# Token statistics of the local layers' MLP: products on 32 rows in column quarters, copied to all rows by transfers

**Profiler page.** The page is one execution under the profiler, slowest core; times in us unless marked ns, Lnnn a source line. Parts: engine busy times, 40 slices in busy tenths (PEclk is TensorE's granted clock), DMA queues, the critical chain, the costliest instruction groups (busy, mean ns, idle before and its releaser), DMA issues.

```text
span 6533.1 us, 129746 instructions
## 1 busy us (share of the span) xinstructions
PE 5913.1 (91%) x51745; PEld 3255.2 (50%) x51745; DVE 4335.4 (66%) x7178; ACT 3443.6 (53%) x5560; POOL 2269.2 (35%) x1589
## 2 busy tenths in 40 slices
PE   7999888999777678998689999999999999999998
PEld 3555554445432224765445555555555555555554
DVE  4656433444278884333778888888878888888885
ACT  3444325666344443434556666666665666666664
POOL 0111101222034442000055555555555555555553
PEclk9999978999778888998899999999999999999998
DMA  5555301222100000000011111111111111111111
GB/s 138 115 116 118 88 0 39 51 50 52 43 5 0 0 0 1 1 0 1 24 33 31 39 43 36 34 47 36 32 43 40 34 40 40 34 37 45 38 36 26
DMA packets 278322, 259.09 MB, mean 40 GB/s; under 512 B 36469, under 2 KB 268950, under 8 KB 277526
## 3 DMA queue, kind: packets, MB, share of 16 engines
q1 hardware_dynamic: 277750, 251.14, 16.6%
HBM read 30.82 MB, written 2.10 MB: 5 GB/s over the span
## 4 chain that ended last, share of the span: by engine, by line
PE 38%; DVE 4%; issue 3%; POOL 3%; ACT 2%; DMA 0%; POOLq 0%; SPq 0%; DVEq 0%; ACTq 0%
PE banks L2222 8%; PE banks L2257 6%; PE banks L2292 5%; PE banks L2277 5%; PE banks L2235 4%; PE banks L2309 3%; PE banks L2331 2%; PE banks L2281 2%; DVE local_probs L2527 2%; PE banks L2242 2%; POOL local_rot L2621 1%; ACT local_probs L2423 1%; POOL local_ssum L2613 1%; DVE local_gate L2552 1%; PE banks L2305 1%
## 5 line engine op out<-in xcount | busy, mean ns | idle before, releaser
L2613 POOL TENSOR_TENSOR local_ssum<-local_sq 128x512 f32<-128x512 f32 x384 | 695.0, 1810 | 2140.9 <-ACT local_sq L2401 2140.7
L2621 POOL TENSOR_TENSOR local_rot<-local_rot,local_inv_all 128x512 f32<-128x512 f32 x768 | 958.8, 1281 | 90.5 <-DMA local_inv_all<-local_inv 90.1
L2222 PE MATMUL banks<-local_y,local_Wqkv 128*128 128x512 f32 x1536 | 821.1, 616 | 64.3 <-ACT local_sq L2401 61.5
L2423 ACT ACTIVATE local_probs<-local_probs,local_npeak 128x1152 f32<-128x1152 f32 x384 | 482.7, 1257 | 353.8 <-DVE local_probs L2527 353.8
L2527 DVE TENSOR_TENSOR local_probs<-banks,band 128x576 f32<-128x576 f32 x768 | 546.2, 753 | 183.4 <-PE banks L2257 178.1
L2507 DVE TENSOR_TENSOR local_rot<-banks,local_rotary_scaled 128x512 f32<-128x512 f32 x768 | 525.8, 685 | 190.0 <-PE banks L2222 184.1
L2401 ACT ACTIVATE local_sq<-banks 128x512 f32<-128x512 f32 x768 | 459.6, 598 | 242.7 <-DVE local_sin L2508 236.0
L2417 ACT COPY local_v<-banks 128x512 f32<-128x512 f32 x384 | 225.3, 587 | 594.7 <-PE banks L2235 594.2
L2514 DVE TENSOR_TENSOR local_rot<-local_rot,local_sin 128x1024 f32<-128x1024 f32 x384 | 502.5, 1308 | 41.1 <-DVE local_sin L2508 1.4
L2257 PEld LDWEIGHTS banks<-local_rot 32*128 32x128 f32 x12288 | 415.4, 185 | 225.1 <-issue 206.2
L2508 DVE TENSOR_TENSOR local_sin<-banks,local_rotary_scaled 128x512 f32<-128x512 f32 x768 | 522.6, 681 | 0.0
(11 more groups left out here) (401 smaller groups left out, 10636.1 us busy)
## 6 DMA issues: line engine op xcount, KB each, us to landing
local_inv_all<-local_inv SPq DMA_DIRECT2D x768, 128.0 KB, 2.7
favor_half_norm_all<-favor_half_norm SPq DMA_DIRECT2D x512, 128.0 KB, 3.0
cosine_inv_all<-cosine_inv SPq DMA_DIRECT2D x256, 128.0 KB, 2.6
favor_rden<-favor_inv SPq DMA_DIRECT2D x256, 64.0 KB, 2.1
local_Wqkv<-in_L_ffn_Wqkv_quads SPq DMA_DIRECT2D x36, 256.0 KB, 2.9
local_Wo<-in_L_ffn_Wo_quads SPq DMA_DIRECT2D x6, 512.0 KB, 4.1
experts_w_W<-in_L_ffn_W SPq DMA_DIRECT2D x1, 2048.0 KB
out<-x SPq DMA_DIRECT2D x8, 256.0 KB, 2.3
```

Source lines behind the costliest of these rows:

```text
L2222: pe.matmul(seqs(banks[:, QK_BANK, :]), Wqkv[:, at:at + P], y_group(g), start=True, stop=True).then_inc(qk_projected, 1)
L2423: act.activation(a, a, ACT.Exp, bias=npeak[:, layer:layer + 1], scale=SCALE).then_inc(exped, 1)
L2613: pool.tensor_tensor(ssum[:, n % 2, m, :], sq[:, 0, :], sq[:, 1, :], ALU.add).then_inc(square_summed, 1)
L2621: pool.tensor_tensor(a, a, twice(inv_all[:, n % 2, m, of_seq(s)]), ALU.mult).then_inc(united, 1)
```

**Starting point.**

- median of three runs: 6543.52 us (6542.13 to 6544.08)
- the profiled execution: 6534.91 us, span 6533.1 us
- TensorE busy over the span: 5913.1 us (91%)
- TensorE busy, 3800 to 4600 us: 787.50 of 800 us
- VectorE, ScalarE, POOL busy, same stretch: 652.12, 505.45, 430.92 us
- granted TensorE clock, same stretch: 1.00
- starts of projections around a normalizing step: 4993.92, 4997.90, 5001.42, 5005.00, 5008.44, 5012.52 us
- last square of that step: 5000.32 to 5000.92 us
- first scores behind it: 5003.80 us

**Task.**

```python
def ffn_layer(x, g, bln, W1, b1, W2, b2):
    mu = x.mean(-1, keepdims=True)
    var = ((x - mu) ** 2).mean(-1, keepdims=True)
    xn = (x - mu) / jnp.sqrt(var + 1e-05) * g + bln
    hg = xn @ W1 + b1
    a, gate = jnp.split(hg, 2, -1)
    return a * jax.nn.gelu(gate, approximate=False) @ W2 + b2
for i in range(DEPTH):        # DEPTH = 6
    x = attn_layer(shift_tokens(x), Wqkv[i], q_scale[i], k_scale[i], Wo[i]) + x
    x = ffn_layer(shift_tokens(x), ln_g[i], ln_b[i], W1[i], b1[i], W2[i], b2[i]) + x
```

**Change tried.** The centering product on TensorE (`center_mlp`, a 128x128 matrix) and VectorE's copy of its result go. In their place four products with 32 columns of ones sum each quarter of 128 tokens into its own 32 rows of the bank; ScalarE takes the mean of 128x128 elements to `token_stat`, four transfers copy each block of 32 rows to all 128 rows, and POOL subtracts. The variance is done in the same quarters, its logarithm and exponential on 128x128 elements, and again four transfers spread the result. The mean is made in step 4G+7 behind the first scores; ScalarE's square of the centered rows moves from behind the second exponential of step 4G+8 to behind the first; POOL's scaling in step 4G+9 moves behind its first sum of squares. The constant `center` and its load go too.

```diff
-                def center_mlp(G):
-                    take_x(centered, G + 1)
+                def mean(G):
+                    take_x(mean_taken, G + 1)
                     pe.wait_ge(added, 2 * G + 2)
-                    pe.matmul(seqs(banks[:, X_BANK, :]), center[:], y_group(G % GROUPS), start=True, stop=True).then_inc(centering, 1)
+                    for c in range(GT):
+                        at = c % ST * P
+                        last = pe.matmul(banks[32 * c:32 * c + 32, X_BANK, 0:P], consts["ones"][:, 0:32],
+                                         y[:, 2 * (G % GROUPS) + c // ST, at:at + P], start=True, stop=True)
+                    last.then_inc(y_summed, 1)
 
                 def variance(G):
                     take_x(var_logged, G + 1)
                     pe.wait_ge(mlp_squared, G + 1)
-                    pe.matmul(banks[:, X_BANK, :], consts["ones"], msq[:], start=True, stop=True).then_inc(var_summed, 1)
+                    for c in range(GT):
+                        last = pe.matmul(banks[32 * c:32 * c + 32, X_BANK, 0:P], consts["ones"][:, 0:32], msq[:, c * P:(c + 1) * P],
+                                         start=True, stop=True)
+                    last.then_inc(var_summed, 1)
 
                 def wide(c, column, signal):
                     lo, m = MLP_CHUNKS[c]
...
                         norm(i - 1)
                     if (e := within(2 * (i - 2))) is not None:
                         score(e)
+                    if (G := mlp_at(i, 7)) is not None:
+                        mean(G)
                     if i < N:
                         project(4 * i + 1)
                     if (e := within(2 * (i - 3) + 1)) is not None:
...
                         project_out(G, 0)
                     if (G := mlp_at(i, 11)) is not None:
                         widen(G, 1)
-                    if (G := mlp_at(i, 8)) is not None:
-                        center_mlp(G)
                     if (G := mlp_at(i, 9)) is not None:
                         make_gate(G, 0)
                     if i < N:
...
                     a = probs[:, e % 3]
                     act.activation(a, a, ACT.Exp, bias=npeak[:, layer:layer + 1], scale=SCALE).then_inc(exped, 1)
 
+                def take_mean(G):
+                    act.wait_ge(y_summed, G + 1)
+                    if G:
+                        act.wait_ge(rstd_sent, 64 * G)
+                    act.activation(token_stat[:], banks[:, X_BANK, 0:P], ACT.Copy, scale=1.0 / D).then_inc(mean_taken, 1)
+
                 def square_mlp(G):
                     act.wait_ge(centered, G + 1)
                     act.activation(msq[:], yc[:], ACT.Square).then_inc(mlp_squared, 1)
 
                 def root(G):
                     act.wait_ge(var_summed, G + 1)
-                    act.activation(msq[:], banks[:, X_BANK, :], ACT.Ln, bias=eps[:], scale=1.0 / D).then_inc(var_logged, 1)
+                    act.wait_ge(mean_sent, 64 * (G + 1))
+                    act.activation(token_stat[:], banks[:, X_BANK, 0:P], ACT.Ln, bias=eps[:], scale=1.0 / D).then_inc(var_logged, 1)
                     act.wait_ge(var_logged, G + 1)
-                    act.activation(msq[:], msq[:], ACT.Exp, scale=-0.5).then_inc(rstd_done, 1)
+                    act.activation(token_stat[:], token_stat[:], ACT.Exp, scale=-0.5).then_inc(rstd_done, 1)
 
                 def make_z(G):
                     layer = G // GROUPS
...
                         invert_norm(i - 1)
                     if (e := within(2 * (i - 2))) is not None:
                         exp(e)
+                    if (G := mlp_at(i, 7)) is not None:
+                        take_mean(G)
+                    if (G := mlp_at(i, 8)) is not None:
+                        square_mlp(G)
                     if i < N:
                         square(4 * i + 1)
                     if (e := within(2 * (i - 3) + 1)) is not None:
...
                         square(4 * i + 2)
                     if (e := within(2 * (i - 2) + 1)) is not None:
                         exp(e)
-                    if (G := mlp_at(i, 8)) is not None:
-                        square_mlp(G)
                     if (G := mlp_at(i, 9)) is not None:
                         take_gate(G, 0)
                     if i < N:
...
                     dve.wait_ge(wo_done, G + 1)
                     for side, a in y_sides(G % GROUPS):
                         dve.tensor_tensor(a, a, seqs(banks[side, X_BANK, :]), ALU.add).then_inc(added, 1)
-
-                def take_centered(G):
-                    dve.wait_ge(centering, G + 1)
-                    dve.tensor_copy(yc[:], banks[:, X_BANK, :]).then_inc(centered, 1)
 
                 def hide(G, c):
                     m, layer = MLP_CHUNKS[c][1], G // GROUPS
...
                         mask(e)
                     if (G := mlp_at(i, 11)) is not None:
                         hide(G, 1)
-                    if (G := mlp_at(i, 8)) is not None:
-                        take_centered(G)
                     if i < N:
                         rotate_start(4 * i + 3)
                         rotate_end(2 * i + 1)
...
                     a = rot[:, (2 * n + m) % ROTATED, :, of_seq(s)]
                     pool.tensor_tensor(a, a, twice(inv_all[:, n % 2, m, of_seq(s)]), ALU.mult).then_inc(united, 1)
 
+                def center_mlp(G):
+                    pool.wait_ge(mean_sent, 64 * (G + 1))
+                    pool.tensor_tensor(seqs(yc[:]), y_group(G % GROUPS), seqs(yc[:]), ALU.subtract).then_inc(centered, 1)
+
                 def scale_mlp(G):
-                    pool.wait_ge(rstd_done, G + 1)
+                    pool.wait_ge(rstd_sent, 64 * (G + 1))
                     pool.tensor_tensor(yc[:], yc[:], msq[:], ALU.mult).then_inc(scaled, 1)
 
                 for i in range(LAST + 1):
+                    if i < N:
+                        sum_squares(2 * i)
                     if (G := mlp_at(i, 9)) is not None:
                         scale_mlp(G)
-                    if i < N:
-                        sum_squares(2 * i)
                     if 1 <= i <= N:
                         for s in range(GB):
                             for m in range(2):
                                 unite(i - 1, s, m)
                     if i < N:
                         sum_squares(2 * i + 1)
+                    if (G := mlp_at(i, 7)) is not None:
+                        center_mlp(G)
 
             @block.sync
             def _(sp):
...
                         rows_c = inv[32 * c:32 * c + 32, n % 2, :]
                         source = bass.AP(rows_c.tensor, rows_c.offset, [rows_c.ap[0], [0, 4], rows_c.ap[-1]])
                         sp.dma_start(inv_all[:, n % 2, c // 2, of_seq(c % 2)], source).then_inc(inv_sent[n % 2], 16)
+
+                def send_token_stat(into, sent):
+                    for c in range(GT):
+                        rows_c = token_stat[32 * c:32 * c + 32, :]
+                        source = bass.AP(rows_c.tensor, rows_c.offset, [rows_c.ap[0], [0, 4], rows_c.ap[-1]])
+                        sp.dma_start(into[:, c * P:(c + 1) * P], source).then_inc(sent, 16)
+
+                def send_mean(G):
+                    sp.wait_ge(mean_taken, G + 1)
+                    if G:
+                        sp.wait_ge(z_ready, G)
+                    send_token_stat(yc, mean_sent)
+
+                def send_rstd(G):
+                    sp.wait_ge(rstd_done, G + 1)
+                    send_token_stat(msq, rstd_sent)
...
+                    if (G := mlp_at(i, 7)) is not None:
+                        send_mean(G)
+                    if (G := mlp_at(i, 8)) is not None:
+                        send_rstd(G)
                     if (G := turn_at(i)) is not None:
                         store(G)
```

More of the change, by code:

```diff
@@ L2069, in local_layers @@
         ln_g, ln_b = sb("ln_g", [P, DEPTH]), sb("ln_b", [P, DEPTH])
-        center, heads = sb("center", [P, P]), sb("heads", [P, 32])
+        heads, token_stat = sb("heads", [P, 32]), sb("token_stat", [P, P])
         base, table = sb("rotary", [P, 2, 2, SEQ]), sb("rotary_scaled", [P, 2, 2, 2, SEQ])
@@ L2094, in local_layers @@
         inv_sent = signals(nc, ctx, "inv_sent_even inv_sent_odd")
-        mlp = (centering, centered, mlp_squared, var_summed, var_logged, rstd_done, scaled, z_ready, gated, gate_taken, gelu_done, widened, hidden,
+        mlp = (y_summed, mean_taken, mean_sent, centered, mlp_squared, var_summed, rstd_sent, var_logged, rstd_done, scaled, z_ready, gated, gate_taken, gelu_done, widened, hidden,
                mlp_out, joined, out_turned, out_added) = signals(
-            nc, ctx, "centering centered mlp_squared var_summed var_logged rstd_done scaled z_ready gated gate_taken gelu_done widened hidden "
+            nc, ctx, "y_summed mean_taken mean_sent centered mlp_squared var_summed rstd_sent var_logged rstd_done scaled z_ready gated gate_taken gelu_done widened hidden "
             "mlp_out joined out_turned out_added")
@@ L2138, in _ @@
```

(5 more changed lines are left out.)

**Forecast.** Bound by a loop: TensorE's projection, VectorE's two rotary products, ScalarE's square, next projection. Per group 1.0 us lost minus 0.35 saved (0.25 + 0.45 less the mean's 0.35) is 0.65, for 48 groups 31 us: 6574 us, range 6528 to 6602.

**Outcome.** The kernel now needs 0.57% more time.

The changed kernel takes 6581.03 us (median of four runs, 6575.9 to 6584.11) against 6543.8 us before: 37 us slower, ratio 1.0057 with a 95% interval of 1.0043 to 1.0071. The profiled execution took 6583.7 us.

What follows compares the result with a forecast made beforehand.

Steps and rivals of the forecast that it cites:

- a second path: Scaling step: the late affine step holds back the copy of v and the third square; next projection about 13.5 instead of 12.5.
- The late scaling: Step 4G+9: POOL's scaling behind its sum of squares ends near 11.5 instead of 4.3, delaying ScalarE's affine step; 1.0 us lost per group.
- Leaving out the centering product: Normalizing step, second half: without this product between two projections about 0.25 us is saved, as the square ends at 4997.61.
- the shorter variance: Normalizing step: four quarter-column products take about 0.35 us instead of 0.96; the following square allows about 0.45 us of that saving.
- The bound by the square: Local stage: saved TensorE time counts only where ScalarE's square is not already the later of the two.
- The mean: One step before normalizing, behind the first scores: its products cost 0.35 us, as TensorE has no room there.
- The transfers: The two transfers, of mean and reciprocal deviation, were said to have several microseconds of room.
- the way to the other side: Late scaling finds slack in later waits on POOL's sums, only the saving stays: 6525 us; chance of faster by over 0.2%: 0.18.
- its three terms: Per group: 1.0 us lost by the late scaling, 0.25 and 0.45 us saved in the normalizing step, 0.35 us for the mean.
- the dropped VectorE copy and the shorter logarithm and exponential: Centering and variance work on VectorE and ScalarE: mostly off the loop, no size given.

**Why the prediction was right, and where its steps missed.**

The forecast was 6574 us in a range of 6528 to 6602, slower; the changed kernel took 6581 us against 6544 before, 37 us more where 31 were forecast. The main cause is the one named: POOL scales the centered rows behind its first sum of squares. ScalarE's affine step waits 2.28 us for them, TensorE's gate product waits 0.82 us for the affine step, and the next projection comes right behind the gate product. Shown twice: with that order alone put into the kernel before, it took 6579.4 us against 6540.1 without it (ratio 1.0050), 39 us more; and with the order alone taken back in the changed kernel, the step behind the normalizing one fell from 15.62 to 14.72 us. The prediction also named a second path, the third square that ScalarE holds behind the affine step. It ends only 0.11 us ahead of the projection, so it is nearly as late; no run separates the two.

Point by point:

- **The late scaling was to cost 1.0 us per group.** The step behind the normalizing one grew by 1.00 us, 14.62 to 15.62. The order alone makes 0.90 of it. The other 0.10 us is in the step's first slot, the time from its first projection to its second (3.58 to 3.68 us): with the variance shortened TensorE stands idle for 0.18 us before the first projection, and the product behind that starts 0.96 us after it instead of 0.86. The Trainium skill, "TensorE: Matmul & The Clock Gate", in the table of specifications at its head, calls the queues of ScalarE, VectorE and GpSimd strict FIFOs. The trace agrees: the copy of v and the square began only behind the affine step, 2.28 us of idle time in a row.
- **Leaving out the centering product was to save 0.25 us, and the shorter variance 0.45 us.** The slots with them fell by 0.23 and 0.38 us, the step by 0.66 in the median. The bound by the square was read right: TensorE idles 0.66 us where the centering product was.
- **The mean was to cost 0.35 us, as TensorE time of its products. The size is right (0.38 us), but that is in part luck: a second limit that the prediction left out gives as much.** TensorE's part is there, the first slot of the mean's step grew from 3.61 to 3.94 us. Yet with the products cut from 128 to 8 columns the step stayed at 15.07 us and the kernel at 6583 us. The hand-over of the shared bank holds the step then: the next product in it waits for ScalarE's copy of the mean, which takes 0.26 us behind an exponential that ends when it did before. In the changed kernel both limits fall together, within 0.1 us. The prediction counted TensorE's work and not the new reader of the bank.
- **The transfers were to have several microseconds of room. Too generous, and wrong for the other order.** Four transfers that spread the reciprocal deviation take 2.5 us to issue in the median (at most 3.6), and the last lands 4.0 to 6.1 us after the exponential. The late scaling begins 7.5 us after it, so 1.4 to 3.5 us are left, and in the changed kernel dropping these transfers moved no steady step. Only in the last two of the 48 groups does the scaling wait for them; dropping them took 9 us off the end of the profiled execution (6571.7 us in the median against 6581.0, the intervals of the ratios overlapping). With the scaling first they are the limit: POOL's sums and rotary rescaling wait behind the scaling, and the kernel took 6563.8 us with them and 6532.5 us without.
- **Hence the way to the other side was misjudged.** The prediction took 6525 us for the case that only the saving stays (48 times its 0.35 us below 6543.5 us would be 6527). With the scaling first the changed kernel takes 6564 us, still slower than before (1.0034, 1.0023 to 1.0045): what the order returns in one step, 39 us, the transfers take back in the next, 23 us. In all but the last groups the late order hid the transfers' lateness, so the two losses do not add.
- **Not foreseen: the first step of each later layer.** There VectorE scales the rotary tables, and POOL's new subtraction of the mean falls on it: one scaling took 1.37 us where it took 0.34 before. Those five steps sum to 104.7 us in the changed kernel and 98.0 before. Each loses 1.0 us to this delay: TensorE idles 3.16 us ahead of its second projection where it idled 2.12. The rest is a slower slot behind that idle time, 6.97 us instead of 5.35 at a granted clock of 0.76 instead of 1.00. It came in four of the five steps in the changed kernel, but in two of the five before, so it is not the subtraction's alone. With the subtraction cut to four columns, in the kernel with the scaling first, the time fell from 6563.8 to 6550.3 us. The Trainium skill, "SBUF — State Buffer", section "Who interferes with whom", says that VectorE in a mode with two ports and GpSimd contend, and that the one that issues first blocks the other for its whole instruction. The trace agrees, though no row names the mode: the scaling that began during POOL's subtraction of 1.32 us ended about 0.14 us after it, and the others kept 0.34 us.

The sum came out near because its three terms did: 1.00 - 0.66 + 0.38 = 0.72 us per group against the 0.65 forecast. The losses in the first steps of the layers and at the end, 6.7 and 4.3 us in the profiled executions, were not in it.

What stays open: the dropped VectorE copy and the shorter logarithm and exponential were called mostly off the loop; no run tested them alone.

**What to carry to other kernels.**

Moving an operation within one engine's fixed order moves everything queued behind its consumers: ask for each moved operation when its input now comes and what waits in line behind the engine that reads its result. A spread over several small transfers is issued one by one and lands as late as the last, so put its consumer where nothing urgent stands behind it in the queue. A new product in a shared accumulator bank has two prices, its columns on TensorE and the read that hands the bank on: find out which of them ends last before you shorten either.

**What the runs showed of the hardware.**

- One of the spreading transfers of 64 KB lands 2.2 us after its issue in the median, up to 4.2 us; four of them, each about 0.6 us in the issuing queue, land 4.0 to 6.1 us after the data is ready. Those of the inverse norms are issued right behind.
- An operation on POOL can lengthen one on VectorE fourfold (0.34 to 1.37 us), and what follows can cost more than the wait. The slower stretch behind it (6.8 to 8.3 us from one projection to the next instead of 5.3) does not come each time: in the traces of the eight kernels it came in 20 of 25 such steps, with 3.1 to 3.2 us of idle time on TensorE, and in 5 of 15 where POOL's subtraction was absent or cut, with 2.12 us. In the step shown here TensorE then idled 3.16 us, and 32 products took 2.15 us that take 1.19 us elsewhere; the mean granted clock, the last figure but two in each row of the following windows of the changed kernel, fell from 1.00 to 0.57, close to the lower level of 1.2 GHz, and came back to 0.96 in the next stretch (columns: stretch, its length, busy time and instructions of the five engine rows, clock, DMA share, GB/s):

```profile
4339.60:4343.40 3.80, 0.68 (x24) 0.49 (x16) 3.77 (x11) 0.61 (x2) 0.00 (x0) 1.00 0.00 0
4343.40:4347.00 3.60, 3.56 (x38) 1.88 (x42) 2.75 (x5) 3.09 (x5) 0.00 (x0) 0.57 0.34 68
4347.00:4350.40 3.40, 3.40 (x26) 1.68 (x19) 1.47 (x2) 0.97 (x3) 3.25 (x3) 0.96 0.30 82
```
